# A selective-scan layer with a ternary-weight FFN on one core: centred tile in SBUF, three shared side banks, and work orders written out for the first and last steps

## The chip, the core and the metric

The kernel runs on one core of one Trainium2 chip. The metric is the device time of one launch in microseconds (us), the median of the runs. Engines are named PE (TensorE), DVE (VectorE), ACT (ScalarE), POOL (GpSimd) and SP (SyncE, which here only issues DMAs).

## The reference, cut to what matters

32 sequences of 256 tokens with 128 features. Everything is float32.

```python
x = x0 + ssm(layernorm(x0))
out = x + ffn(layernorm(x))

def ssm(x):                                   # x: [32, 256, 128]
    u = silu(conv3(x, conv_w))                # three taps along the tokens
    B, C = split(u @ W_bc + b_bc)             # 16 states each
    dt = softplus((u @ W_dt + b_dt) @ W_dtp + b_dtp)
    h[t] = exp(A * dt[t]) * h[t-1] + B[t] * x[t] * dt[t]   # per feature and state, A = -exp(A_log)
    return sum_n(C[t] * h[t]) + x * Dcoeff

def ffn(x):                                   # w1: 512 x 128, w2: 128 x 512, both quantised to -1, 0, 1
    h = gelu(layer_norm(x, g1, b1) @ tern(w1).T + b1)
    return layer_norm(h, g2, b2) @ tern(w2).T + b2
```

## The kernel before

Features lie on the 128 partitions and tokens on the free axis. The 8192 tokens are cut into 17 chunks: the first and the last hold one sequence (256 tokens), the 15 between hold two (512). A chunk passes three parts.

**Front** (functions with `front_`, `convolve`, `silu`, `pre`, `softplus`, `time_step`, `time_z`, `fill_C`, `copy_C`): PE centres the tile with a matrix (`front_center`, L646), ACT squares it, PE averages the squares (L652), ACT makes the reciprocal root as Ln and Exp (`rstd_f`, L360, L362), POOL multiplies the uncentred tile with it (`xr`, L274). As that tile isn't centred, the centring is folded into the three convolution matrices and the skip matrix (`conv_c`, made at the start from `diag` by L617 and L495), and once more PE centres `xr` for the product x·dt (`center_z`, L678), which DVE multiplies with dt straight from PSUM (`time_z`, L540). SP then copies the pair (dt, x·dt) of `drive_in` into `rep` with 16 DMAs (`replicate`, L209), so that each group of 32 features lies four times over the partitions, once for each of four states.

**Scan.** The 16 states are worked off in 4 units of 4. For each unit PE spreads B (`spread_B`, L684), DVE forms the driven term (`drive`, L568) and runs the recurrence (`scan`, L579), ACT makes the decays (`decays`, four ACTIVATEs at L347), POOL multiplies with C (`gate`, L288), and PE sums the states into `y_ps` (`sum_states`, L701).

**Back and tail** (`residual` L548, `back_`, `first` L726, `gelu` L407, `squares`, `hidden_sums`, `tail_`, `second` L755, `clamp` L553, `tail_scale` L559, `result`): the second layer norm, the FFN, its inner layer norm and the sum.

PSUM has eight banks: four hold `driven`, one `y_ps`, three are `side[0..2]`, through which all other products of PE pass. `side[0]` is for `spread_B` alone; the other products share `side[1]` and `side[2]`. `freed(...)` names the instruction whose reading frees a bank.

There is no scheduler. Each engine runs a loop over steps `s`, in which it works on several chunks at once: in step `s` the scan is at chunk `s`, the front at `s+2`, the back at `s-1`, the tail at `s-2` or `s-3`. In the first and the last steps `live(c)` only drops what has no chunk. ACT's activation tables are loaded where a function needs another set; the loop names one load (L458), the compiler puts in the others (rows with ACT_TABLE_LOAD at L347, L367, L407).

In this document "unit (c, i)" is unit i of chunk c, and T(c) is the moment at which `scan(c, 0)` ends.

## Time and profile before

| | us |
|---|---|
| median of 3 runs (lowest, highest) | 581.84 (581.73, 582.51) |
| the profiled execution's own time | 582.53 |
| its span, first to last instruction | 580.7 |
| busy: PE, DVE, ACT, POOL | 515.5, 489.4, 483.0, 398.5 |

All four engines are busy most of the span and none all of it. So the shares do not say what bounds the kernel: that is read from one step of the steady part (about 31.4 us), and the start and the end of the program are read apart from it. A row of the timeline gives start, duration, engine, line, operation, tiles, and in brackets the idle time before it with what ended it.

### The profile page before, as it was taken

Reading aid. Unit: us, or ns where it says so; the run is one execution under the profiler, and the core shown is the slowest. Engines: PE = TensorE matmul, PEld = TensorE weight load, DVE = VectorE, ACT = ScalarE, POOL = GpSimd, SP = SyncE. Lnnn points to the kernel's source line nnn. Section 1 sums busy time; section 2 is a strip of 40 time slices with the busy share of each in tenths; the row PEclk is TensorE's granted clock in tenths of the full one; section 3 lists DMA queues with packets and bytes.
Section 4 is the critical chain, followed back from the end, with each engine's and each line's share of the span. In section 5 each row is a group of like instructions: output and inputs, shape, how many; then the busy total and the mean of one; then the engine's idle time right before and its main releaser. Section 6 shows DMA issues by size and latency. Waiting matters only on the chain.

```text
span 580.7 us, 6001 instructions
## 1 busy us (share of the span) xinstructions
PE 515.5 (89%) x1734; PEld 190.2 (33%) x1734; DVE 489.4 (84%) x249; ACT 483.0 (83%) x702; POOL 398.5 (69%) x174
## 2 busy tenths in 40 slices
PE   6868659889999999999999999999999999978975
PEld 3433213323333333333232333333333323322333
DVE  4537898979999999999999999998999999998610
ACT  3456787989999999999999999999999989876753
POOL 2106576767778687977777777868797878877730
PEclk9998798989999999999999999999999999999997
DMA  3136671817264553728091826355462818151000
GB/s 106 40 86 157 161 180 26 197 32 178 77 154 109 122 150 89 183 55 217 21 220 33 202 71 163 110 126 146 93 170 56 198 24 206 34 129 53 1 24 21
DMA packets 30527, 64.19 MB, mean 111 GB/s; under 512 B 6296, under 2 KB 8096, under 8 KB 30496
## 3 DMA queue, kind: packets, MB, share of 16 engines
q1 hardware_dynamic: 30496, 63.82, 44.4%
q8 instruction: 14, 0.23, 0.2%
q14 instruction: 17, 0.14, 0.1%
HBM read 9.27 MB, written 4.19 MB: 23 GB/s over the span
## 4 chain that ended last, share of the span: by engine, by line
PE 55%; ACT 15%; issue 13%; DVE 8%; POOL 4%; SPq 3%; DMA 1%; POOLq 0%; DVEq 0%
PE y_ps L701 8%; PE side L684 8%; PE side L660 7%; ACT decay L347 6%; PE side L726 5%; PE side L736 4%; SPq L209 3%; DVE state L579 3%; ACT L407 3%; ACT L347 3%; POOL state L288 3%; PE side L678 3%; DVE driven L568 2%; PE side L652 2%; PE side L708 2%
## 5 line engine op out<-in xcount | busy, mean ns | idle before, releaser
L288 POOL TENSOR_TENSOR state<-state,C_rep 128x2048 f32<-128x2048 f32 (+1 forms) x68 | 291.0, 4281 | 35.3 <-DVE state L579 35.3
L579 DVE TENSOR_TENSOR_SCAN state<-decay,driven 128x2048 f32<-128x2048 f32 (+1 forms) x68 | 283.2, 4165 | 3.2 <-ACT decay L347 1.9
L568 DVE SCALAR_TENSOR_TENSOR driven<-side,consts,rep 128x2048 f32<-128x2048 f32 (+1 forms) x68 | 151.7, 2231 | 22.7 <-PE side L684 16.6
L347 ACT ACTIVATE decay<-rep,neg_a 128x510 f32<-128x510 f32 (+1 forms) x272 | 166.2, 683 | 0.2
L726 PE MATMUL side<-x2r,w1c 128*128 128x512 f32 (+1 forms) x136 | 69.0, 613 | 27.3 <-ACT hid L407 18.8
L684 PE MATMUL side<-u,consts 128*128 128x512 f32 (+1 forms) x136 | 69.2, 591 | 4.1 <-DVE driven L568 4.1
L701 PE MATMUL y_ps<-state,gather 128*32 128x512 f32 (+1 forms) x544 | 65.9, 580 | 0.2 <-POOL state L288 0.2
L755 PE MATMUL side<-hid,w2c 128*128 128x512 f32 (+1 forms) x136 | 58.8, 577 | 0.0
L294 POOL TENSOR_TENSOR x2r<-x,rstd_b 128x512 f32<-128x512 f32 (+1 forms) x17 | 20.7, 1217 | 55.1 <-ACT rstd_b L399 55.1
L407 ACT ACTIVATE hid<-side,bias 128x512 f32<-128x512 f32 (+1 forms) x68 | 43.2, 660 | 17.0 <-PE side L726 16.8
L281 POOL TENSOR_TENSOR drive_in<-relu_pre,soft_pre 128x512 f32<-128x512 f32 (+1 forms) x17 | 20.5, 1205 | 53.0 <-ACT soft_pre L379 53.0
L660 PE MATMUL side<-xr,conv_c 128*128 128x512 f32 (+1 forms) x102 | 48.0, 610 | 2.6 <-POOL xr L274 1.6
L726 PEld LDWEIGHTS side<-x2r,w1c 128*128 128x128 f32 x136 | 23.8, 194 | 69.3 <-ACT hid L407 35.9
L684 PEld LDWEIGHTS side<-u,consts 128*128 128x128 f32 x136 | 26.5, 198 | 38.6 <-issue 28.4
L755 PEld LDWEIGHTS side<-hid,w2c 128*128 128x128 f32 x136 | 26.7, 197 | 29.2 <-issue 28.2
L274 POOL TENSOR_TENSOR xr<-xf,rstd_f 128x512 f32<-128x512 f32 (+1 forms) x17 | 20.5, 1207 | 19.4 <-ACT rstd_f L362 18.2
L553 DVE TENSOR_SCALAR var_t<-side 128x512 f32<-128x512 f32 (+1 forms) x17 | 11.2, 659 | 25.0 <-PE side L750 25.0
L413 ACT ACTIVATE hid_sq<-hid 128x2048 f32<-128x2048 f32 (+1 forms) x17 | 30.8, 1810 | 0.2
L307 POOL TENSOR_TENSOR ob<-ob,t 128x512 f32<-128x512 f32 (+1 forms) x17 | 20.6, 1213 | 14.5 <-DVE t L559 14.5
L660 PEld LDWEIGHTS side<-xr,conv_c 128*128 128x128 f32 x102 | 19.6, 204 | 30.9 <-issue 25.7
L678 PE MATMUL side<-xr,center 128*128 128x512 f32 (+1 forms) x34 | 20.6, 692 | 10.0 <-ACT soft_pre L375 10.0
L701 PEld LDWEIGHTS y_ps<-state,gather 128*32 128x32 f32 x544 | 12.6, 109 | 47.0 <-issue 44.5
(113 smaller groups left out, 643.3 us busy)
## 6 DMA issues: line engine op xcount, KB each, us to landing
rep<-drive_in SPq DMA_DIRECT2D x240, 128.0 KB, 2.4
C_rep<-c_sb SPq DMA_DIRECT2D x60, 256.0 KB, 4.7
xf<-xT SPq DMA_DIRECT2D x15, 256.0 KB, 3.5
xb<-xT SPq DMA_DIRECT2D x15, 256.0 KB, 4.1
outT<-ob SPq DMA_DIRECT2D x15, 256.0 KB, 2.7
rep<-drive_in SPq DMA_DIRECT2D x32, 64.0 KB, 2.0
C_rep<-c_sb SPq DMA_DIRECT2D x8, 128.0 KB, 2.7
consts<-cols SPq DMA_DIRECT2D x1, 512.0 KB, 4.0
```

The costliest lines, as they stand in the source:

```text
L288: g.tensor_tensor(h, h, wide(C_rep[:, c % 2, i], c).unsqueeze(1).broadcast_to([P, JS, width(c)]), ALU.mult).then_inc(s_gate, 1)
L347: last = a.activation(starts(groups(decay[:, n % DECAYS], c)[:, j]), starts(wide(rep[:, c % 2, j], c)), ACT.Exp, scale=neg_a[:, JS * i + j ...
L407: a.activation(wide(hid[:, k], c), wide(side[FIRST_BANK[k]], c), ACT.Gelu, bias=bias1[:, k:k + 1]).then_inc(s_gelu, 1)
L413: a.activation(hid_sq[:, :, 0:width(c)], hid[:, :, 0:width(c)], ACT.Square).then_inc(s_hsq, 1)
L568: v.scalar_tensor_tensor(groups(driven, c), wide(side[0], c).unsqueeze(1).broadcast_to([P, JS, width(c)]), col("bB")[:, i:i + 1], rep[:, c ...
L579: v.tensor_tensor_scan(state[:, n % STATES, 0:size], decay[:, n % DECAYS, 0:size], driven[:, 0:size], 0.0, ALU.mult, ALU.add).then_inc(s_s ...
L660: last = mm(seqs(wide(side[2], c)), conv_c[:, n], inner(c, n), start=(n == 0), stop=(n == 2))
L678: mm(seqs(wide(side[1], c)), center[:, :], inner(c), start=True, stop=True).then_inc(s_z, 1)
L684: mm(wide(side[0], c), col("wB")[:, i * P:(i + 1) * P], wide(u[:, c % 2], c), start=True, stop=True).then_inc(s_B, 1)
L701: last = mm(wide(y_ps[LANES * j:LANES * (j + 1)], c), gather[:, :], groups(state[:, n % STATES], c)[:, j], start=False, stop=(i == UNITS - ...
L726: mm(wide(side[FIRST_BANK[k]], c), w1c[:, k * P:(k + 1) * P], wide(x2r, c), start=True, stop=True).then_inc(s_first, 1)
L755: last = mm(wide(side[1], c), w2c[:, k], hid[:, k, 0:width(c)], start=(k == 0), stop=(k == HC - 1))
```

## The change

1. ACT copies the centred tile from PSUM to a new SBUF tile `xc` (`front_copy`), and POOL scales `xc`. So `xr` is centred: the convolution and skip matrices are the plain diagonal ones (`conv_d`), the fold at the start is gone, and so is `center_z`. x·dt becomes a POOL multiply of two SBUF tiles.
2. B's products no longer have a bank of their own: units 0 to 3 use side banks 2, 2, 1, 1, and all products are spread anew over the three banks. Each waits by name for the last reader of its bank.
3. The front runs one step earlier (chunk `s+3`), and the order inside a step is new on every engine. The first steps (through chunk 0's units) and the last are written out.
4. The three table loads of a step are named. The last of them and `front_rstd` stand under `if live(s + 3)`.
5. For chunk 0, SP issues 8 of the 16 replicating DMAs and ACT the other 8.
6. The setup's constants are made in another order and in `driven`'s banks.

The tile copied and scaled, and what POOL and ACT get:

```diff
-FIRST_BANK = (2, 1, 2, 1)
+FIRST_BANK = (0, 1, 2, 0)
+SPREAD_BANK = (2, 2, 1, 1)
...
+                for j in range(JS if c else JS // 2):
+                    replicate_group(sp, c, j)
...
-                g.tensor_tensor(inner(c), seqs(wide(xf[:, c % 2], c)), seqs(wide(rstd_f, c)),
-                                ALU.mult).then_inc(s_xr, 1)
+                g.tensor_tensor(inner(c), seqs(wide(xc, c)), seqs(wide(rstd_f, c)), ALU.mult).then_inc(s_xr, 1)
...
+            def time_z(c):
+                pool.wait_ge(s_dt, c + 1)
+                pool.wait_ge(s_xr, c + 1)
+                g.tensor_tensor(seqs(drive_in[:, width(c):2 * width(c)]), inner(c), seqs(wide(drive_in, c)),
+                                ALU.mult).then_inc(s_dtx, 1)
...
+            def front_copy(c):
+                act.wait_ge(s_cen, c + 1)
+                wait(act, s_xr, c)
+                a.copy(wide(xc, c), wide(side[1], c)).then_inc(s_xc, 1)
...
-            def center_z(c, s):
-                pe.wait_ge(s_xr, c + 1)
-                freed((s + 2, s_abs, 1, 1))
-                mm(seqs(wide(side[1], c)), center[:, :], inner(c), start=True, stop=True).then_inc(s_z, 1)
```

POOL's steady step:

```diff
+            for s in range(1, n_chunks - 1):
+                time_z(s + 1)
+                gate(s, 0)
+                back_scale(s - 1)
+                gate(s, 1)
+                gate(s, 2)
+                gate(s, 3)
+                if live(s + 3):
+                    front_scale(s + 3)
                 if live(s + 2):
...
+                    time_step(s + 2)
+                result_base(s - 1)
                 if live(s - 2):
...
+                    result(s - 2)
```

ACT, from the first steps' list, and its steady step:

```diff
+            front_rstd(1)
+            softplus(0)
+            copy_C(0)
+            replicate_first_chunk()
+            front_square(2)
+            act.preload_act_table_set(SILU)
+            silu(1)
+            act.preload_act_table_set(EXP_LN)
+            softplus(1)
+            decays(0, 0)
...
+                    copy_sums(s - 2)
+                decays(s, 0)
                 if live(s - 2):
                     mean_square(s - 2)
...
+                softplus(s + 1)
+                decays(s, 1)
+                copy_C(s + 1)
...
+                    front_square(s + 3)
+                    front_copy(s + 3)
+                back_square(s - 1)
+                decays(s, 2)
+                back_rstd(s - 1)
+                decays(s, 3)
+                act.preload_act_table_set(GELU)
+                gelu(s - 1)
+                squares(s - 1)
                 if live(s + 2):
+                    act.preload_act_table_set(SILU)
                     silu(s + 2)
...
+                if live(s + 3):
                     act.preload_act_table_set(EXP_LN)
+                    front_rstd(s + 3)
```

PE, from the first steps' list, and its steady step:

```diff
+            spread_B(0, 0, (s_lnf, 2))
+            pre(1, (s_u, 2))
+            constant_products()
+            fill_C(1, (s_abs, 2))
+            front_var(2, (s_drive, 1))
+            front_center(3, (s_xc, 3))
+            spread_B(0, 1, (s_lnf, 3))
...
+                    tail_var(s - 2, latest((s - 2, s_m2, 1, 1), (s - 1, s_drive, UNITS, 4)))
+                fill_C(s + 1, latest((s + 1, s_abs, 1, 1)))
+                sum_states(s - 1, 3)
+                spread_B(s, 1, latest((s, s_drive, UNITS, 1)))
...
+                    front_center(s + 3, latest((s - 2, s_clamp, 1, 1), (s - 1, s_drive, UNITS, 4)))
+                back_center(s - 1, latest((s + 1, s_c, 1, 1)))
+                skip_term(s)
+                spread_B(s, 2, latest((s + 3, s_xc, 1, 1), (s - 2, s_clamp, 1, 1), (s - 1, s_drive, UNITS, 4)))
+                back_var(s - 1, latest((s - 1, s_sq2, 1, 1)))
...
+                    second(s - 2, latest((s, s_drive, UNITS, 2)))
+                sum_states(s, 0)
+                first(s - 1, 0, latest((s - 1, s_ln2, 1, 1)))
+                first(s - 1, 1, latest((s, s_drive, UNITS, 3)))
+                first(s - 1, 2, latest((s - 2, s_t1, 1, 1), (s, s_drive, UNITS, 2)))
+                first(s - 1, 3, latest((s - 1, s_gelu, HC, 1)))
+                spread_B(s, 3, latest((s - 1, s_gelu, HC, 2)))
...
+                    convolve(s + 2, latest((s - 1, s_gelu, HC, 4)))
...
+                    front_var(s + 3, latest((s - 1, s_gelu, HC, 3)))
+                hidden_sums(s - 1, latest((s, s_drive, UNITS, 4)))
+                spread_B(s + 1, 0, latest((s + 3, s_lnf, 1, 1), (s - 1, s_gelu, HC, 3)))
+                sum_states(s, 1)
+                tail_mean(s - 1, latest((s - 1, s_sumsc, 1, 1)))
...
+                    pre(s + 2, latest((s + 2, s_u, 1, 1), (s - 1, s_gelu, HC, 4)))
```

`latest(...)` gives the first of its entries whose chunk exists, as `freed` did. The last steps of DVE, ACT, POOL and PE are lists in the same manner.

DVE in a steady step, before, from the end of a chunk's first scan (`driven` is L568, `state` L579, `drive_in` the product x·dt, `x` the residual, `var_t` the clamp, `t` the tail's scaling):

```order
L540 TENSOR_TENSOR drive_in<-side,drive_in 128x512
L548 TENSOR_TENSOR x<-y_ps,xb 128x512
L568 SCALAR_TENSOR_TENSOR driven<-side,consts,rep 128x2048
L579 SCALAR_TENSOR_TENSOR state<-decay,driven 128x2048
L568 SCALAR_TENSOR_TENSOR driven<-side,consts,rep 128x2048
L553 TENSOR_SCALAR var_t<-side 128x512
L579 SCALAR_TENSOR_TENSOR state<-decay,driven 128x2048
L568 SCALAR_TENSOR_TENSOR driven<-side,consts,rep 128x2048
L559 TENSOR_TENSOR t<-side,rstd_t 128x512
```

The same place now (`driven` L690, `state` L701, `var_t` L675, `x` L670, `t` L681):

```order
L675 TENSOR_SCALAR var_t<-side 128x512
L670 TENSOR_TENSOR x<-y_ps,xb 128x512
L690 SCALAR_TENSOR_TENSOR driven<-side,consts,rep 128x2048
L701 SCALAR_TENSOR_TENSOR state<-decay,driven 128x2048
L690 SCALAR_TENSOR_TENSOR driven<-side,consts,rep 128x2048
L681 TENSOR_TENSOR t<-side,rstd_t 128x512
L701 SCALAR_TENSOR_TENSOR state<-decay,driven 128x2048
```

`drive_in` has left DVE, and the clamp stands where it was, ahead of the residual.

ACT in a steady step, before, from the silu of chunk s+2 (`u`) to the squares of chunk s-1:

```order
L367 ACT_TABLE_LOAD
L367 ACTIVATE u<-side 128x512
L347 ACT_TABLE_LOAD
L347 ACTIVATE decay<-rep,neg_a 128x2x255 x4
L407 ACT_TABLE_LOAD
L407 ACTIVATE hid<-side,bias 128x512 x4
L458 ACT_TABLE_LOAD
L413 ACTIVATE hid_sq<-hid 128x2048
```

The same work now, from the gelu (`hid`) to the front's reciprocal root of chunk s+3:

```order
L546 ACT_TABLE_LOAD
L472 ACTIVATE hid<-side,bias 128x512 x4
L478 ACTIVATE hid_sq<-hid 128x2048
L550 ACT_TABLE_LOAD
L432 ACTIVATE u<-side 128x512
L553 ACT_TABLE_LOAD
L425 ACTIVATE rstd_f<-side,eps_f 128x512
```

Three loads stand in a step where there were four; the squares run under gelu's tables.

ACT around the decays of chunk 15, before:

```order
L374 ACTIVATE relu_pre<-side,b_pre 128x256
L375 ACTIVATE soft_pre<-side,b_pre 128x256
L377 ACTIVATE soft_pre<-soft_pre 128x256
L379 ACTIVATE soft_pre<-soft_pre 128x256
L418 COPY sums<-side 128x512
L347 ACTIVATE decay<-rep,neg_a 128x2x255 x4
L385 ACTIVATE c_sb<-side,consts 128x256
```

The same place now, the first step after the last `front_rstd`:

```order
L483 COPY sums<-side 128x512
L405 ACT_TABLE_LOAD
L405 ACTIVATE decay<-rep,neg_a 128x2x255 x4
L488 ACTIVATE mean_sq<-side 128x512
L439 ACTIVATE relu_pre<-side,b_pre 128x256
L440 ACTIVATE soft_pre<-side,b_pre 128x256
L442 ACTIVATE soft_pre<-soft_pre 128x256
L444 ACT_TABLE_LOAD
L444 ACTIVATE soft_pre<-soft_pre 128x256
L405 ACT_TABLE_LOAD
L405 ACTIVATE decay<-rep,neg_a 128x2x255 x4
L450 ACTIVATE c_sb<-side,consts 128x256
```

With no named load of the joint Ln and Exp set ahead of it, each change between Ln and Exp has a load of its own from here on; two more stand at each `tail_rstd` and `back_rstd` until the next named EXP_LN load at L570.

## Rows read from the trace of the kernel before

**Rows 1.** Windows: stretch, length, busy by engine, granted clock, DMA share, GB/s.

```profile
62.00:64.00 2.00, 1.03 (x2) 0.55 (x3) 2.00 (x1) 1.94 (x4) 0.00 (x0) 0.50 0.68 196
...
257.00:288.40 31.40, 30.12 (x101) 10.29 (x100) 29.50 (x14) 29.09 (x42) 24.66 (x10) 1.00 0.51 126
```

**Rows 2.** Timeline of DVE, one steady step.

```profile
255.66 0.69 DVE L540 TENSOR_TENSOR drive_in<-side,drive_in 128x512 f32<-128x512 f32 x1
256.37 0.69 DVE L548 TENSOR_TENSOR x<-y_ps,xb 128x512 f32<-128x512 f32 x1
256.98 2.35 DVE L568 SCALAR_TENSOR_TENSOR driven<-side,consts,rep 128x2048 f32<-128x2048 f32 x1
259.37 4.42 DVE L579 TENSOR_TENSOR_SCAN state<-decay,driven 128x2048 f32<-128x2048 f32 x1
263.89 2.36 DVE L568 SCALAR_TENSOR_TENSOR driven<-side,consts,rep 128x2048 f32<-128x2048 f32 x1
267.07 0.69 DVE L553 TENSOR_SCALAR var_t<-side 128x512 f32<-128x512 f32 x1 [0.82 <-PE side L750]
...
272.19 2.36 DVE L568 SCALAR_TENSOR_TENSOR driven<-side,consts,rep 128x2048 f32<-128x2048 f32 x1
274.45 0.68 DVE L559 TENSOR_TENSOR t<-side,rstd_t 128x512 f32<-128x512 f32 x1
275.05 4.41 DVE L579 TENSOR_TENSOR_SCAN state<-decay,driven 128x2048 f32<-128x2048 f32 x1
280.15 2.36 DVE L568 SCALAR_TENSOR_TENSOR driven<-side,consts,rep 128x2048 f32<-128x2048 f32 x1 [0.69 <-PE side L684]
```

**Rows 3.** Groups by line.

```profile
L418 ACT COPY sums<-side 128x512 f32<-128x512 f32 (+1 forms) x17 | 9.3, 546 | 3.5 <-PE side L736 3.5
L281 POOL TENSOR_TENSOR drive_in<-relu_pre,soft_pre 128x512 f32<-128x512 f32 (+1 forms) x17 | 20.5, 1205 | 53.0 <-ACT soft_pre L379 53.0
```

**Rows 4.** Timeline of all engines, one steady step.

```profile
239.16 3.60 PE L755 MATMUL side<-hid,w2c 128*128 128x512 f32 x8
...
241.27 2.56 ACT L347 ACTIVATE decay<-rep,neg_a 128x510 f32<-128x510 f32 x4
...
243.84 1.28 ACT L407 ACT_TABLE_LOAD   x1
245.13 1.26 ACT L407 ACTIVATE hid<-side,bias 128x512 f32<-128x512 f32 x2
...
256.83 4.53 POOL L288 TENSOR_TENSOR state<-state,C_rep 128x2048 f32<-128x2048 f32 x1
```

**Rows 5.** Timeline of all engines, the start.

```profile
5.71 1.19 PE L652 MATMUL side<-sq_f,avg_d 128*128 128x256 f32 x2 [1.40 <-ACT sq_f L355]
...
10.70 2.93 PE L660 MATMUL side<-xr,conv_c 128*128 128x256 f32 x6 [0.85 <-DVE conv_c L495]
...
21.96 0.42 DVE L540 TENSOR_TENSOR drive_in<-side,drive_in 128x256 f32<-128x256 f32 x1
...
22.41 10.13 SPq L209 DMA_DIRECT2D rep<-drive_in  x16
...
23.83 1.91 PE L626 MATMUL driven<-hid_sq,center 128*128 128x512 f32 x2
...
30.90 0.69 DVE L529 COPY w1c<-driven 128x512 f32<-128x512 f32 x1 [8.52 <-PE y_ps L633]
...
38.72 2.29 DVE L579 TENSOR_TENSOR_SCAN state<-decay,driven 128x1024 f32<-128x1024 f32 x1 [1.93 <-ACT decay L347]
...
60.52 4.42 DVE L579 TENSOR_TENSOR_SCAN state<-decay,driven 128x2048 f32<-128x2048 f32 x1
```

**Rows 6.** Timeline of all engines, the end.

```profile
505.62 0.40 DVE L540 TENSOR_TENSOR drive_in<-side,drive_in 128x256 f32<-128x256 f32 x1
...
564.86 0.84 ACT L407 ACTIVATE hid<-side,bias 128x256 f32<-128x256 f32 x2
...
567.04 1.28 ACT L458 ACT_TABLE_LOAD   x1
```

642 lines of the change are left out of this document (360 added, 282 removed).

## The prediction

> **What bounds the kernel now.** The busy shares of the page (89, 84, 83 and 69%) name nobody, so I read windows first: one step of the steady part is 31.40 us, with PE busy 30.12, DVE 29.50, ACT 29.09 and POOL 24.66 [rows 1]. A full stretch of PE overlaps itself (eight matmuls of `second` count 3.60, about 0.43 from one start to the next [rows 4]), so its 30.12 is no floor. Then DVE's own timeline, where no end is modelled [rows 2]: a drive starts, 2.39 later its scan (256.98 to 259.37), 4.52 later the next drive (263.89). A pair costs 6.91, four pairs 27.64. Between them stand four small instructions: x·dt 0.71 (255.66 to 256.37), residual 0.61, and clamp and tail scaling, each slipped in between a drive and its scan, where it adds 0.47 (272.19 to 275.05 is 2.86, against 2.39). That makes 29.90; the two idle times in brackets, 0.82 for the clamp's product and 0.69 for B's product, give 31.4. So DVE is the bound, and 1.5 us a step are waits for PE.
>
> I cut the span at T(1) and T(15). T(1) = 60.52 + 4.42 = 64.9 [rows 5]. T(15) is where the x·dt of chunk 16 starts, 505.6 [rows 6]. The rest to 580.7 is 75.1. Three terms then: 64.9, 440.7 (14 steps), 75.1.
>
> **The steady step.** DVE loses x·dt and keeps three small instructions. The clamp moves between the first scan and the residual, where such an instruction costs 0.71 and not 0.47. Floor: 27.64 + 0.71 + 0.61 + 0.47 = 29.43 us.
>
> ACT gains a copy, which the trace does not show; the nearest row is the PSUM copy at L418, 0.55 [rows 3], and with its start overlapped it could be 0.46. It loses one of four loads of 1.28 [rows 4]. 29.09 + 0.55 - 1.28 = 28.4, with some 0.3 of gaps 28.7. POOL gains one multiply of two SBUF tiles, 1.2 to 1.3 like L281 [rows 3], 24.66 + 1.27 = 25.9. PE loses `center_z`, two matmuls. So DVE stays the bound, ACT 0.7 behind it. Whether DVE gets there depends on its waits, so I laid one step out from these durations, with T(s) = 0.
>
> - DVE: clamp to 0.7, residual to 1.3, drive 1 at 1.3, drive 2 at 8.2, drive 3 at 15.6, drive (s+1, 0) at 22.5, its scan 24.9 to 29.4.
> - ACT: `tail_rstd` waits for the clamp, starts at 1.45; front square, copy and back square to 4.3; decays 2 to 6.7; `rstd_b` to 8.1; decays 3 to 10.7; load; gelu from 11.9 to 14.5; squares to 16.4; load, silu, load, `rstd_f` to 20.9; sums; decays (s+1, 0) end at 23.8, needed at 24.9; softplus to 26.8; decays (s+1, 1); `copy_C`.
> - POOL: gate 3 of a step can't start before its scan ends at 22.4 and takes 4.53 [rows 4]; behind it stand five small ones, 6.6 together, so the next gate 0 starts about 4.4 after T, ends at 8.9, and `back_scale` follows to 10.2. Gate 1 then ends at 14.7, before scan 2 does (15.5): POOL has caught up.
> - PE: `front_center` waits for the clamp until 1.4 (a bubble of some 2 us, its queue behind it: `back_center`, skip, B 2, `back_var`, `second`, to 9.2); the state sums; first 0 at 10.3, first 3 after gelu 0 at 12.9; B 3 ends at 14.7, needed at 15.6; the convolution waits for the last gelu, 14.6 to 17.2; the sums wait for drive 3; B (s+1, 0) waits for the Ln of `rstd_f` (20.3) and ends at 21.2, needed at 22.5.
>
> No wait reaches DVE, but the margins are about 1 us each (B 3 0.9, B 0 1.3, decays 0 1.1). SP's 16 DMAs [rows 5] start when x·dt is ready at 4.4 and have landed at 16.7, 5 us early; the four other transfers of the step go ahead of them in time that SP has. So 29.43 it is. Steps 1 and 2 have smaller or no small instructions (28.1 and 28.9). Fourteen steps: 28.1 + 28.9 + 12 x 29.43 = 410. Upper bound: the waits of today stay, 1.5 a step, 431. Lower: 410, DVE has nothing else to shed. I take 410, near which all the laid-out margins lie.
>
> **The start.** Before, x·dt of chunk 0 stood at 21.96 on DVE behind the quantisation, and SP issued its 16 DMAs for 10.13 after it [rows 5]. Matmuls at the start have durations of the low level: a 256-wide product 1.19, a 512-wide 1.91. Now: convolution 0 from about 9.2, as PE first centres chunk 1, to 12.1 (2.93 [rows 5]); silu, load, `rstd_f` of chunk 1, softplus to 17.3; POOL multiplies twice, x·dt at 18.9. Two queues issue 8 DMAs each, 5.05, to 23.9, landed near 26. But ACT issues too and only then goes on: square, load, silu 1 (26.2), load. PE has been idle some 4 us, and in such a place the granted clock fell to 0.50, the 1.2 GHz level (62 to 64 us [rows 1]). So `pre(1)` takes 2 us, softplus 1 ends at 31.0, decays (0, 0) at 32.7. Behind `pre(1)` on PE stand the constants' products, 7.0 (23.83 to 30.86, the end from 30.90 of DVE's copy [rows 5]), to 35.3; `finish_constants` 2.0, which now stands ahead of scan (0, 0): it starts at 37.4, against 38.72. From there the units of chunk 0 follow PE (B 1 behind the front's products, 41.5) and then DVE: scan (0, 3) ends at 52.4, while `silu(2)` and its loads hold decays (1, 0) until 54.6. Scan (1, 0) ends at 59.2. T(1) = 59.3, 5.6 earlier.
>
> Bounds: the issue of a DMA on ACT isn't in the trace; SP's 0.63 each is the nearest row. If it costs ACT nothing and PE stays at the high level, T(1) is 54; if the two queues issue no faster than one, 5 us later, 64. I take 59.3.
> The Trainium skill (DMA: Bandwidth & Descriptors, "Issuing engines are not separate DMA queues") says that starting DMAs on several engines saves only the sequencer's time, usually little beside the transfer; here the row says that this time is what counts, 10.13 of some 12. By the page's "usually small" the two queues would give nothing and the sum would be 5 us higher.
>
> **The end.** Here a gain is lost. `front_rstd` and with it the named EXP_LN load end with step 13. From the decays of chunk 15 on, ACT has a load at each change between Ln and Exp (the order of ACT shows them): 18 loads from the squares of chunk 13 to the end, where there were 10. Eight more by 1.28 = 10.3 us of ACT. In step 15 they fit into ACT's free places (no front there): decays (15, 1) and (15, 3) end 1.7 and 2.1 before their scans. Decays (16, 0) are 0.9 late; the mean square of chunk 14 ends at 28.6 after T(15), so the clamp that DVE has ahead of drive (16, 1) ends at 31.2 and not 26.7; `rstd_b` of chunk 15 ends at 40.3 for four loads, and POOL's gates (16, 1) to (16, 3) stand behind its `back_scale`: they end at 48.8. The residual of chunk 16 is at 50, the first gelu of chunk 16 at 60. Before it was at 564.86 - 505.6 = 59.3 [rows 6]. From there 15.8 to the end, less the load ahead of the squares, 1.28 [rows 6]: 14.5. Term: 74.5. Without the extra loads the same layout gives 67.5. Bounds 71 and 79 (the first where the loads hit only idle time, the second with PE at the low level after the gaps).
> The Trainium skill (ScalarE: Activation LUTs, "What ACT_TABLE_LOAD costs") puts a drain of 1.38 beside the 1.28 of each load. The trace does not agree: decays start at 241.27, the load at 243.84 and the gelu at 245.13 [rows 4], so 1.29 is all. By the page's drain the eight extra loads would cost 11 more in the end.
>
> **The sum.** 59.3 + 410 + 74.5 = 543.8 of span. The profiled execution took 582.5 for a span of 580.7, so 1.8 around it: 545.6. It lay 0.7 over the median of the runs. I say 545 us, against 581.84.
>
> **Rivals.**
> 1. The margins of 1 us don't hold. A B product or the decays come late once or twice a step, since three banks serve all products and every one names the last reader. For it: before, a bank of its own for B and still 0.69 of wait; ACT is within 0.7 of DVE. Against it: the layout. With 0.4 to 1.2 of wait a step the 14 steps take 416 to 427: 551 to 562, say 556.
> 2. The start and end go better: T(1) 55 and an end of 71: 538. For it: PE is busier before 16 us than it was and may reach its high level. Against: ACT issues DMAs and stands between.
> 3. Slower: POOL's queue turns round. `time_step(s+2)` waits for softplus on ACT, and behind it stand both results, x·dt, gate 0 and `back_scale`. It has 1.5 us to spare (softplus at 26.8, POOL there at 28.4). If softplus came 5 us or more later, gate 0, x2r and the gelu would come 3.5 later, and B 3 (0.9 to spare) would hold DVE for 2.6 a step. From 2.6 on (37 over 14 steps) nothing is gained: 582 and up, 590 with the start's bound of 64.
> 4. The change doesn't do what it says in the steady part, that is the compiler puts further loads into each step. The order of ACT shows three, so this holds for the last steps alone, and is in the sum.
>
> **How the numbers follow.** Forecast 0.60, with a range of its own of 540 to 551. Rival 1 0.23, rival 2 0.12, rival 3 0.04; 0.01 for a gain that everything eats up exactly. The range 537 to 559 holds the forecast, rival 2's middle and most of rival 1. What this kernel's measurement can tell from no change is about 0.2%, 1.2 us. Faster 0.95, within it 0.01, slower 0.04.
>
> **What would show it.** Steps: scan (s, 0) ends 29.4 apart, with no bracket of over 0.1 on a DVE row; the clamp directly behind the first scan. ACT: three loads a step and 65 in all. Start: the first replicated chunk landed near 26, scan (0, 0) near 37, T(1) near 59. End: 74 us from T(15), with loads at `tail_rstd` and `back_rstd`, and the residual of chunk 16 near T(15) + 50. Wrong if a steady step shows DVE waiting for PE or ACT by over 0.3, if T(1) is off by over 4, or if the end is under 70.

## The result, and the profile after

| | before | after |
|---|---|---|
| median (lowest, highest), us | 581.79 (577.7, 582.51), 4 runs | 538.65 (537.18, 540.99), 4 runs |
| profiled execution, its span | 582.53, 580.7 | 540.99, 539.2 |
| T(1) | 64.9 | 59.1 |
| 14 steps, T(1) to T(15) | 440.7 | 407.3 |
| a steady step | 31.40 | 29.14 |
| T(15) to the end | 75.1 | 72.8 |

The ratio is 0.928, with a 95% interval of 0.922 to 0.933. Forecast was 545.

The page's busy row and one steady step of the kernel after, as windows (length, then PE, PE's weight loads, DVE, ACT, POOL, granted clock, DMA share, GB/s); it answers to [rows 1]:

```profile
PE 491.1 (91%) x1698; PEld 182.5 (34%) x1698; DVE 478.0 (89%) x231; ACT 480.4 (89%) x713; POOL 417.0 (77%) x191
```

```profile
345.21:374.35 29.14, 28.72 (x106) 9.97 (x98) 28.70 (x11) 28.11 (x42) 25.71 (x11) 1.00 0.55 131
```

DVE's timeline in a steady step after, the counterpart of [rows 2]:

```profile
407.83 0.67 DVE L675 TENSOR_SCALAR var_t<-side 128x512 f32<-128x512 f32 x1
408.41 0.68 DVE L670 TENSOR_TENSOR x<-y_ps,xb 128x512 f32<-128x512 f32 x1
409.01 2.35 DVE L690 SCALAR_TENSOR_TENSOR driven<-side,consts,rep 128x2048 f32<-128x2048 f32 x1
411.39 4.42 DVE L701 TENSOR_TENSOR_SCAN state<-decay,driven 128x2048 f32<-128x2048 f32 x1
415.92 2.36 DVE L690 SCALAR_TENSOR_TENSOR driven<-side,consts,rep 128x2048 f32<-128x2048 f32 x1
418.19 0.68 DVE L681 TENSOR_TENSOR t<-side,rstd_t 128x512 f32<-128x512 f32 x1
...
432.64 4.42 DVE L701 TENSOR_TENSOR_SCAN state<-decay,driven 128x2048 f32<-128x2048 f32 x1
436.97 0.67 DVE L675 TENSOR_SCALAR var_t<-side 128x512 f32<-128x512 f32 x1
```

No row has a bracket (an idle time before it), and the step repeats at 29.14 or 29.15 eleven times. The clamp (L675) stands directly behind the first scan, ahead of the residual (L670). It did not stand there before: there it came behind the second drive, inside the pair of drive and scan [rows 2]. From here T(c) is taken as the scan's start plus 4.33, where the next row starts (432.64 to 436.97).

The start after, all engines (it answers to [rows 5]):

```profile
19.32 5.40 SPq L196 DMA_DIRECT2D rep<-drive_in  x8
19.33 5.11 ACTq L196 DMA_DIRECT2D rep<-drive_in  x8
...
26.44 1.29 DVE L690 SCALAR_TENSOR_TENSOR driven<-side,consts,rep 128x1024 f32<-128x1024 f32 x1 [4.03 <-DMA rep<-drive_in]
...
27.19 1.19 PE L812 MATMUL side<-u,w_pre 128*128 128x512 f32 x1 [4.64 <-ACT u L432]
...
36.10 0.69 DVE L656 COPY w1c<-driven 128x512 f32<-128x512 f32 x1 [8.37 <-PE driven L783]
...
37.75 2.29 DVE L701 TENSOR_TENSOR_SCAN state<-decay,driven 128x1024 f32<-128x1024 f32 x1
```

Its granted clock, as windows:

```profile
26.00:28.00 2.00, 0.81 (x1) 0.50 (x2) 1.29 (x1) 1.97 (x3) 0.00 (x0) 0.50 0.78 168
30.00:32.00 2.00, 2.00 (x9) 1.48 (x7) 0.00 (x0) 1.94 (x4) 0.06 (x1) 0.50 0.00 0
```

The transfer is there at 26.4. But PE gets `u` of chunk 1 only after 4.64 of idle time, because ACT was issuing DMAs for 5.11, and then PE runs at 0.50 (the 1.2 GHz level). The constants (L656 waits 8.37 for PE's products), not the transfer, release the first scan.

The end after (it answers to [rows 6]):

```profile
469.75 2.05 PE L844 MATMUL side<-x,center 128*128 128x512 f32 x2 [2.39 <-ACT c_sb L450]
...
478.69 0.69 DVE L681 TENSOR_TENSOR t<-side,rstd_t 128x512 f32<-128x512 f32 x1 [1.82 <-PE side L884]
...
480.43 1.27 POOL L325 TENSOR_TENSOR x2r<-x,rstd_b 128x512 f32<-128x512 f32 x1 [6.30 <-ACT rstd_b L464]
...
486.94 2.36 DVE L690 SCALAR_TENSOR_TENSOR driven<-side,consts,rep 128x2048 f32<-128x2048 f32 x1 [3.23 <-PE side L822]
...
516.74 0.42 DVE L670 TENSOR_TENSOR x<-y_ps,xb 128x256 f32<-128x256 f32 x1 [4.06 <-PE y_ps L837]
...
527.53 1.83 ACT L472 ACTIVATE hid<-side,bias 128x256 f32<-128x256 f32 x4 [0.36 <-PE side L855]
```

### The profile page after: what moved, and what is told of

Read it like the earlier page. It is cut to its first block, busy times and chain, and to the rows that moved or that the text cites. A ratio compares the mean times of both kernels' runs of the same rounds, so it can differ in the third digit from the quotient of the medians.

```text
span 539.2 us, 5989 instructions
## 1 busy us (share of the span) xinstructions
PE 491.1 (91%) x1698; PEld 182.5 (34%) x1698; DVE 478.0 (89%) x231; ACT 480.4 (89%) x713; POOL 417.0 (77%) x191
## 4 chain that ended last, share of the span: by engine, by line
DVE 50%; issue 25%; PE 8%; POOL 8%; ACT 6%; ACTq 1%; DMA 1%; DVEq 0%; SPq 0%; POOLq 0%
DVE state L701 30%; DVE driven L690 17%; POOL state L319 5%; ACT decay L405 2%; DVE t L681 2%; DVE x L670 1%; PE side L865 1%; PE side L855 1%; ACTq L196 1%; PE y_ps L837 1%; DMA consts<-cols 1%; POOL drive_in L306 1%; PE side L822 1%; PE side L884 1%; POOL drive_in L311 1%
## 5 line engine op out<-in xcount | busy, mean ns | idle before, releaser
L701 DVE TENSOR_TENSOR_SCAN state<-decay,driven 128x2048 f32<-128x2048 f32 (+1 forms) x68 | 283.3, 4167 | 2.2 <-ACT decay L405 0.5
L690 DVE SCALAR_TENSOR_TENSOR driven<-side,consts,rep 128x2048 f32<-128x2048 f32 (+1 forms) x68 | 151.7, 2231 | 15.5 <-PE side L822 6.2
L822 PE MATMUL side<-u,consts 128*128 128x512 f32 (+1 forms) x136 | 73.1, 621 | 6.1 <-ACT rstd_f L425 3.6
L837 PE MATMUL y_ps<-state,gather 128*32 128x512 f32 (+1 forms) x544 | 69.3, 583 | 4.2 <-POOL state L319 4.0
L855 PE MATMUL side<-x2r,w1c 128*128 128x512 f32 (+1 forms) x136 | 62.6, 599 | 8.8 <-POOL x2r L325 5.5
L804 PE MATMUL side<-xr,conv_d 128*128 128x512 f32 (+1 forms) x102 | 46.3, 592 | 0.1
L822 PEld LDWEIGHTS side<-u,consts 128*128 128x128 f32 x136 | 24.2, 200 | 51.8 <-issue 28.8
L300 POOL TENSOR_TENSOR xr<-xc,rstd_f 128x512 f32<-128x512 f32 (+1 forms) x17 | 21.0, 1234 | 21.2 <-ACT rstd_f L427 21.2
L837 PEld LDWEIGHTS y_ps<-state,gather 128*32 128x32 f32 x544 | 10.8, 108 | 54.1 <-issue 36.0
L804 PEld LDWEIGHTS side<-xr,conv_d 128*128 128x128 f32 x102 | 19.5, 201 | 28.3 <-issue 27.3
L332 POOL TENSOR_SCALAR ob<-x,const 128x512 f32<-128x512 f32 (+1 forms) x17 | 25.4, 1493 | 0.0
L790 PE MATMUL side<-xf,center 128*128 128x512 f32 (+1 forms) x34 | 19.9, 671 | 3.6 <-DMA xf<-xT 3.1
```

The lines of the kernel that those rows point to most:

```text
L690: v.scalar_tensor_tensor(groups(driven, c), wide(side[SPREAD_BANK[i]], c).unsqueeze(1).broadcast_to([P, JS, width(c)]), col("bB")[:, i:i + ...
L701: v.tensor_tensor_scan(state[:, n % STATES, 0:size], decay[:, n % DECAYS, 0:size], driven[:, 0:size], 0.0, ALU.mult, ALU.add).then_inc(s_s ...
L804: last = mm(seqs(wide(side[0], c)), conv_d[:, n], inner(c, n), start=(n == 0), stop=(n == 2))
L822: mm(wide(side[SPREAD_BANK[i]], c), col("wB")[:, i * P:(i + 1) * P], wide(u[:, c % 2], c), start=True, stop=True).then_inc(s_B, 1)
L837: last = mm(wide(y_ps[LANES * j:LANES * (j + 1)], c), gather[:, :], groups(state[:, n % STATES], c)[:, j], start=False, stop=(i == UNITS - ...
L855: mm(wide(side[FIRST_BANK[k]], c), w1c[:, k * P:(k + 1) * P], wide(x2r, c), start=True, stop=True).then_inc(s_first, 1)
```

## The experiments

Eleven variants, and the kernel after once more. All but e5 are the kernel after with an edit; e5 is the kernel before with one. "T(2)", "step", "T(15)" and "end" (T(15) to the last instruction) are of the profiled execution. The start differs from one execution to the next, and the end in part too, as e0 and what follows it tell. The variants were measured in four series: e1 to e4; e0, e5, e6, e8; e9 to e11; e12. Across series only the ratios are strictly comparable.

| | median (lowest, highest) | ratio to before, 95% | T(2) | step | T(15) | end |
|---|---|---|---|---|---|---|
| before | | | 98.0 | 31.40 | 505.6 | 75.1 |
| after | 538.65 (537.2, 541.0) | 0.922 to 0.933 | 87.8 | 29.14 | 466.4 | 72.8 |
| e0 after again | 538.85 (537.3, 540.4) | 0.924 to 0.932 | 87.3 | 29.14 | 465.9 | 72.7 |
| e1 named loads | 531.32 (530.9, 534.8) | 0.910 to 0.919 | 84.0 | 29.14 | 462.3 | 66.8 |
| e2 one queue | 535.96 (534.5, 536.6) | 0.917 to 0.924 | 82.3 | 29.14 | 460.6 | 73.0 |
| e3 fourth load | 548.66 (547.7, 549.7) | 0.939 to 0.946 | 85.6 | 30.12 | 475.6 | 71.8 |
| e4 x·dt on DVE | 559.69 (557.0, 561.2) | 0.957 to 0.965 | 89.0 | 30.03, 30.52 | 482.5 | 74.7 |
| e5 tile alone | 580.34 (577.6, 585.1) | 0.996 to 1.002 | 92.3 | 31.57 | 499.7 | 76.1 |
| e6 joined | 530.45 (530.3, 531.7) | 0.910 to 0.917 | 82.4 | 29.14 | 460.9 | 67.9 |
| e8 fillers | 537.30 (535.2, 540.3) | 0.920 to 0.930 | 82.2 | 29.14 | 460.5 | 72.9 |
| e9 residual twice | 548.08 (544.9, 549.5) | 0.941 to 0.948 | 83.6 | 29.74 | 469.9 | 73.2 |
| e10 no clamp | 543.22 (538.5, 546.3) | 0.928 to 0.942 | 81.1 | 29.62 | 463.6 | 73.1 |
| e11 joined, fillers | 527.25 (526.5, 527.8) | 0.905 to 0.911 | 81.3 | 29.14 | 459.7 | 65.2 |
| e12 last | 528.82 (527.5, 529.2) | 0.905 to 0.911 | 80.9 | 29.14 | 459.4 | 67.8 |

### What gave the gain of a step: e5, e9, e4

**The tile alone (e5).** The kernel before, its banks and orders kept:

```diff
-seqs(wide(xf[:, c % 2], c)), seqs(wide(rstd_f, c))
+seqs(wide(xc, c)), seqs(wide(rstd_f, c))
...
                 if live(s + 1):
                     time_step(s + 1)
+                    time_z(s + 1)          # POOL
...
                     front_square(s + 2)
+                    front_copy(s + 2)      # ACT
...
-                if live(s + 1):
-                    time_z(s + 1)          # DVE
```

> The kernel before with one part of the change: the centred tile is copied to SBUF by ACT, scaled by POOL from there, and x*dt is made by POOL from SBUF, so that DVE has 11 operations in a step in place of 12 and PE one product less. The bank for the B products alone and the common order stay. Theory A (DVE's rows bound the step, and what it sheds is gained whatever the banks are): x*dt's 0.71 and the 0.3 hidden before it go, a step of 30.4 in place of 31.40, and some 568 us. Theory B (with one bank for B the drives wait for a B product that waits for the drive before it, and these waits grow by what DVE sheds): the step stays at 31.4 and the brackets at the drives grow by 0.7 to 1.0; 582 us, or up to 587 if the 1.27 on POOL delay the gates.

Theory B in its number. DVE has one operation less, and the step is 31.57 and not 30.4. DVE's timeline in e5, and the product of PE that averages the front's squares, in e5 and then in the kernel before:

```profile
275.72 4.42 DVE L588 TENSOR_TENSOR_SCAN state<-decay,driven 128x2048 f32<-128x2048 f32 x1
280.09 0.69 DVE L557 TENSOR_TENSOR x<-y_ps,xb 128x512 f32<-128x512 f32 x1
...
291.82 0.69 DVE L562 TENSOR_SCALAR var_t<-side 128x512 f32<-128x512 f32 x1 [1.85 <-PE side L752]
...
304.90 2.36 DVE L577 SCALAR_TENSOR_TENSOR driven<-side,consts,rep 128x2048 f32<-128x2048 f32 x1 [0.69 <-PE side L686]
```

```profile
287.77 1.10 PE L659 MATMUL side<-sq_f,avg_d 128*128 128x512 f32 x2 [0.58 <-ACT xc L369]
```

```profile
263.02 1.10 PE L652 MATMUL side<-sq_f,avg_d 128*128 128x512 f32 x2
```

The clamp's wait was 0.82 before [rows 2] and is 1.85 here, 1.03 more; the drive's 0.69 is unchanged. From the first scan to the residual there are 4.37 here (275.72 to 280.09) and were 5.22 before (251.15 to 256.37), so x·dt had cost 0.85 and not 0.71: before, it started 4.51 after its scan (255.66), at the moment at which POOL's dt ended (254.36 + 1.27 = 255.63), a wait that shows no bracket. These 0.85, and 0.17 by which the step grew, make up the 1.03.

So what DVE shed went into one wait for PE. But e5 does not only take work off DVE. Its copy of the tile on ACT stands ahead of the product that averages the squares, and that product now waits 0.58 for it; before, it had no bracket. The clamp's product stands on PE behind it, so up to 0.58 of the 1.03 can be the copy's. What taking x·dt off DVE would give without the copy was not measured.

**The banks and orders with a twelfth operation (e9).**

```diff
+                v.tensor_tensor(wide(spare[:, c % 2], c), wide(y_ps, c), wide(xb[:, c % 2], c), ALU.add)
                 v.tensor_tensor(wide(x2[:, c % 2], c), wide(y_ps, c), wide(xb[:, c % 2], c), ALU.add).then_inc(s_x2, 1)
```

> The changed kernel with one operation more on DVE in each step: the residual's sum of y_ps and xb is made a second time, into a tile that nobody reads. It costs what x*dt cost DVE before (one operand from PSUM, 128x512), without another product on PE and without a bank. It parts the gain per step: theory A (the banks and the orders gave most of it, DVE's fewer rows the rest): a step of 29.14 + 0.6 = 29.75, T(15) 8 to 9 us later and some 547 us, which is still 1.65 per step better than before. Theory B (with DVE back at twelve rows the old waits for B and tail_var come back): a step above 30.5 and 558 us or more.

Theory A to the hundredth: 29.74, and no bracket on a DVE row of a steady step. With as many DVE operations as before, everything else in the change gives 31.40 - 29.74 = 1.66 of the 2.26 per step; shedding the operation gives 0.60. "Everything else" is the banks and orders, and with them the fourth table load that ACT lost: e3 below puts one back, and the step grows by 0.98. No run parts the two.

**x·dt back on DVE, from the SBUF tile (e4).**

```diff
+            def time_z(c):                 # DVE
+                dve.wait_ge(s_dt, c + 1)
+                dve.wait_ge(s_xr, c + 1)
+                v.tensor_tensor(seqs(drive_in[:, width(c):2 * width(c)]), inner(c), seqs(wide(drive_in, c)), ALU.mult)
...
                 scan(s, 0)
+                time_z(s + 1)
                 if live(s - 2):
                     clamp(s - 2)
```

> The changed kernel with the product x.dt back on DVE, behind the first scan of a step, both inputs from SBUF. Theory A (DVE is the bound and the product costs it 0.6 us a step): a step takes 29.7, 8 to 10 us slower. Theory B (a DVE multiply of two SBUF tiles stands still while POOL runs a multiply that reads SBUF): the product waits for a POOL gate of 4.5 us in many steps, or a gate for it, and rows of 0.69 grow to several us; 20 us slower or more. The Trainium skill (SBUF, State Buffer) describes such an exclusive port; theory B is what it would do here.

Timeline of DVE and POOL in e4, in a step of 30.52 and in one of 30.03:

```profile
268.89 1.29 POOL L306 TENSOR_TENSOR drive_in<-relu_pre,soft_pre 128x512 f32<-128x512 f32 x1
270.15 1.57 POOL L326 TENSOR_SCALAR ob<-x,const 128x512 f32<-128x512 f32 x1
270.21 1.18 DVE L659 TENSOR_TENSOR drive_in<-xr,drive_in 128x512 f32<-128x512 f32 x1 [0.18 <-POOL drive_in L306]
...
300.67 2.10 POOL L326 TENSOR_SCALAR ob<-x,const 128x512 f32<-128x512 f32 x1
300.72 0.69 DVE L659 TENSOR_TENSOR drive_in<-xr,drive_in 128x512 f32<-128x512 f32 x1 [0.17 <-POOL drive_in L306]
```

Neither theory exactly. In the steps of 30.52, x·dt took 1.18 and POOL's operation beside it its usual 1.57. In those of 30.03, x·dt took 0.69, as with one operand in PSUM [rows 2], and POOL's took 2.10. So one of the two loses about 0.5 and the other nothing, and only DVE's loss lengthens the step. The 0.3 by which even the short steps exceed e9's fit a start 0.27 late, since x·dt waits for POOL's dt (4.60 behind its scan's start, 265.61 to 270.21, and not 4.33). In all, x·dt costs 0.89 or 1.38 of step from two SBUF operands, where it had cost 0.85 with one in PSUM. On POOL it costs the step nothing that shows.

### How far the next bound is: e3, e10

**One more table load (e3).**

```diff
                 gelu(s - 1)
+                act.preload_act_table_set(EXP_LN)
                 squares(s - 1)
```

> The changed kernel with one more table load in each step, between the gelu and the squares (75 loads instead of 65). Theory A (ACT is 0.5 to 0.7 us a step behind DVE as the next bound): a step goes from 29.14 to between 29.8 and 30.8, DVE shows waits for decays or for B's products, 8 to 20 us slower. Theory B (ACT has room for 1.28 us): a step stays within 0.1 of 29.14, at most 2 us slower.

ACT and PE in e3:

```profile
370.59 1.28 ACT L548 ACT_TABLE_LOAD   x1
...
371.88 1.91 ACT L478 ACTIVATE hid_sq<-hid 128x2048 f32<-128x2048 f32 x1
...
377.75 1.13 PE L823 MATMUL side<-u,consts 128*128 128x512 f32 x2 [1.51 <-ACT rstd_f L425]
```

Theory A. 1.28 more on ACT cost 0.98 a step (30.12), so ACT had 0.3 to give. PE's B product now waits 1.51 for `rstd_f`, against some 0.2 in the kernel after, as the layout of the prediction would have it for a later ACT.

**One operation less on DVE (e10).**

```diff
-                a.activation(wide(rstd_t, c), wide(var_t, c), ACT.Ln).then_inc(s_lnt, 1)
+                a.activation(wide(rstd_t, c), wide(side[1], c), ACT.Ln, bias=eps_f[:, 0:1]).then_inc(s_lnt, 1)
...
-                    clamp(s - 2)
```

> The changed kernel with one operation less on DVE in each step: the clamp is left out (the maximum of the variance with 0 is not taken, EPS is added as the bias of ACT's Ln, which reads the bank itself). Theory A (DVE's rows alone set the step of 29.14, and the next bound is as far as the busy sums say, 28.70 on ACT): a step of 28.5 to 28.7, T(15) 6 to 9 us earlier, some 531 us. Theory B (ACT, with its 28.70 and its waits for the first products, is in the same ring already): a step of 29.0 to 29.14 with brackets at DVE's drives that take the 0.6 freed, and 538 us.

Both theories fall: the step grew to 29.62. (The 28.70 named there is DVE's busy time; ACT's is 28.11, plus brackets of 0.59.) PE's bank is now freed by ACT's Ln, not by DVE's clamp. Rows of DVE, PE and ACT in e10:

```profile
316.78 0.69 DVE L670 TENSOR_TENSOR x<-y_ps,xb 128x512 f32<-128x512 f32 x1 [0.54 <-PE y_ps L827]
317.81 2.36 DVE L685 SCALAR_TENSOR_TENSOR driven<-side,consts,rep 128x2048 f32<-128x2048 f32 x1 [0.34 <-PE side L812]
...
318.31 1.10 PE L780 MATMUL side<-xf,center 128*128 128x512 f32 x2 [0.54 <-ACT rstd_t L493]
...
319.44 0.60 ACT L413 ACTIVATE sq_f<-side 128x512 f32<-128x512 f32 x1 [0.62 <-PE side L780]
```

ACT waits 0.62 for PE's centring, PE waits 0.54 for ACT's Ln, and as ACT's other rows stand one behind the other, this looks like a ring of the two that sets the step (read from the rows, not tested). DVE's 0.60 turned into brackets and 0.48 more was lost. The median is 4.4 above e0's (of another series, and both spread over several us). So e10 does not show how far the next bound is, since it moved the bank's release as well. By e3, ACT and PE are some 0.3 behind DVE at 29.14.

### The end: e1

```diff
+                act.preload_act_table_set(EXP_LN)
                 if live(s + 3):
-                    act.preload_act_table_set(EXP_LN)
                     front_rstd(s + 3)
```

> The changed kernel with the EXP_LN load named in steps 14 and 15 too: 55 table loads instead of 65, all ten of them behind the squares of chunk 13. Theory A (the loads of the last steps stand on the path: in step 15 they push the gelu of chunk 14 and with it the product B (15, 3), and after it the reciprocal roots that hold POOL's gates): T(15) stays near 466.4, the two waits of DVE in step 15 (1.82 and 3.23) go, the first gelu of chunk 16 comes some 8 us earlier than the 61.1 after T(15), the whole is 6 to 9 us faster. Theory B (ACT had idle time for them, the end hangs on DVE's scans and PE's products): at most 2 us faster.

Theory A: the median is 7.3 us lower. DVE's timeline of e1, for the two rows with 1.82 and 3.23 above:

```profile
472.69 0.68 DVE L681 TENSOR_TENSOR t<-side,rstd_t 128x512 f32<-128x512 f32 x1
...
477.80 2.36 DVE L690 SCALAR_TENSOR_TENSOR driven<-side,consts,rep 128x2048 f32<-128x2048 f32 x1
```

Both waits are gone. T(15) to the end is 66.8 against 72.8, so the line is worth 6.0 there. The rest of the 7.3 is the start, where the code is the same. The first gelu of chunk 16 comes 6.0 sooner (T(15) + 55.1 against 61.1), not 8. The same code of the end took 67.9 in e6 and 65.2 in e11, so the 6.0 is uncertain by more than 1.

### The start: e0, e2, e8, e6, e11, e12

**The same kernel again (e0).**

> The changed kernel once more, unchanged, beside the runs that follow. Theory A (the start is not the same from run to run, since the granted clock of TensorE between 16 and 38 us is not): the median is again between 537 and 541 and the second step begins between 84 and 88 us, with the steps at 29.14 and the end at 72.8 as before. Theory B (the 87.8 of the profile is the kernel's own): 87.8 again within 0.3.

Theory A for the median; the profile alone (T(2) 87.3 against 87.8) would not have told. Of the eight runs of the kernel after, four have a mean granted clock of 0.981 and take 537.2 to 537.8, the others have 0.961 or 0.967 and take 539.6 to 541.0. Both profiles are of the latter kind. e1 has the same code in the start, and in its profile, with a granted clock of 1.00 from 32 us where the kernel after has 0.50, T(1) is 55.0 and T(2) is 84.0.

**One queue (e2).**

```diff
-                for j in range(JS if c else JS // 2):
+                for j in range(JS):
...
-            replicate_first_chunk()
```

> The changed kernel with all 16 replicating DMAs of chunk 0 on SP, none on ACT. Theory A (the constants' products on PE, which wait behind the silu of chunk 1 on ACT, hold scan (0, 0), not the replicated tile): the tile lands 5 us later (31.5), but ACT goes on 5 us earlier, so the constants are ready near 32 and scan (0, 0) starts at 34 to 35 instead of 37.75; 2 to 3 us faster. Theory B (the landing of the tile is the path, as the two queues suggest): 4 to 5 us slower.

Theory A. The start of e2 (behind the removed line all line numbers are one lower):

```profile
19.02 10.11 SPq L196 DMA_DIRECT2D rep<-drive_in  x16
...
23.03 0.60 ACT L432 ACTIVATE u<-side 128x512 f32<-128x512 f32 x1 [2.30 <-PE side L803]
...
30.69 1.29 DVE L689 SCALAR_TENSOR_TENSOR driven<-side,consts,rep 128x1024 f32<-128x1024 f32 x1 [8.59 <-DMA rep<-drive_in]
...
33.52 2.29 DVE L700 TENSOR_TENSOR_SCAN state<-decay,driven 128x1024 f32<-128x1024 f32 x1
```

The transfer lands 4.3 later, and the first scan starts 4.2 sooner: silu of chunk 1 stands at 23.03 and not at 26.45, PE has no gap there, and the constants are done while the transfer still runs. Part of the 5.5 between the two values of T(2) is the clock: against e1's profile, two queues with PE at 1.00 from 32 us, it is 1.7.

**Fillers in PE's gap (e8).** Four products nobody reads:

```diff
+            for n in range(4):
+                mm(driven[:, 2 * CHUNK:3 * CHUNK], center[:, :], conv_d[:, :, :].rearrange("p n q -> p (n q)"), start=True, stop=True)
             pre(1, (s_u, 2))
```

> The changed kernel with four products of 512 columns more on PE, whose result nobody reads, in the place where PE stands 4.6 us waiting for silu(1) while ACT issues DMAs. Theory A (the granted clock of 0.50 from 26 to 38 us follows from that idle stretch): pre(1) and the constants' products run at the upper level, 4.6 us in place of 8.9 from pre(1) to the end of the constants; scan(0,0) at 34 in place of 37.75, the second step at 84 and some 535 us. Theory B (the clock falls there whatever PE does): rows of 1.9 for a product of 512 columns as before, the second step at 87.8 and 539 us, or 1 to 2 more if the four products delay pre(1).

Theory A in the profile, but the times don't settle it. There the clock is 1.00 from 14 to 40 us, `pre(1)` takes 1.10, the constants are done at 31.1 and scan (0, 0) starts at 32.83. T(2) is 82.2, as in e2: with PE at the high level throughout, two queues are no worse than one. But the clock was at 1.00 from 16 us already, ahead of the fillers, where it was 0.50 in the kernel after; and of four runs two had a clock of 0.984 (535.2, 535.8), two 0.968 to 0.970 (538.8, 540.3). The interval overlaps e0's.

**Joined (e6)**: e1 and e2, and `finish_constants()` one line up, ahead of `drive(0, 0)`.

> The changed kernel with three edits: the table of Exp and Ln loaded by name in the last steps too, chunk 0 replicated by SP's queue alone, and the constants finished on DVE ahead of the first drive, where DVE waits for the transfer anyway. Theory A (the three add up): the second step begins at 82.3 - 1.5 = 80.8, steps of 29.14, T(15) 459.2, an end of 66.8, 526.0 + 1.8 in the profile and a median of 526 to 528. Theory B (in the start it is ACT or the transfer that the first steps wait for, so that DVE's 1.5 earlier only becomes waiting): the second step at 82.3, 529 to 530.

Theory B. Scan (0, 0) starts at 31.65, 1.9 sooner than in e2, and T(2) is 82.4, as in e2. The gain became a wait for PE. The median is 530.45, and the end took 67.9 where e1's took 66.8. **With three more fillers (e11)** in PE's gap ahead of `front_var(2)`:

```diff
             fill_C(1, (s_abs, 2))
+            pe.wait_ge(s_dve, SETUP_ALL)
+            for n in range(3):
+                mm(driven[:, 2 * CHUNK:3 * CHUNK], center[:, :], conv_d[:, :, :].rearrange("p n q -> p (n q)"), start=True, stop=True)
             front_var(2, (s_drive, 1))
```

> The joined kernel (table by name in the last steps, one queue for chunk 0, constants finished ahead of the first drive) with three products of 512 columns more on PE while it waits for the first drive. Theory A (the 1.5 us that the joined kernel won at scan(0,0) were lost again because PE stood idle for 4.14 us and was granted 0.50 from 32 to 40 us, so that drive(0,1) waited 2.47 for its B product): the granted clock stays at 1.00 there, the wait at drive(0,1) falls below 1.0, the second step begins 1.5 to 2 us earlier than the joined kernel's 78.06 minus 2.39 of its scan's start, and the median is 528.5 to 529. Theory B (it is not the clock): no change, 530.5.

(The 78.06 is the start of scan (2, 0) in e6; it is 76.93 in e11.) PE and DVE in e6:

```profile
31.76 2.05 PE L795 MATMUL side<-sq_f,avg_d 128*128 128x512 f32 x2 [4.14 <-DVE driven L689]
...
36.40 1.29 DVE L689 SCALAR_TENSOR_TENSOR driven<-side,consts,rep 128x1024 f32<-128x1024 f32 x1 [2.47 <-PE side L821]
```

and in e11:

```profile
29.88 2.84 PE L905 MATMUL driven<-conv_d,center 128*128 128x512 f32 x6 [0.91 <-DVE w2c L659]
32.56 1.02 PE L795 MATMUL side<-sq_f,avg_d 128*128 128x512 f32 x2
...
35.10 1.29 DVE L689 SCALAR_TENSOR_TENSOR driven<-side,consts,rep 128x1024 f32<-128x1024 f32 x1 [1.13 <-PE side L821]
```

Theory A, with 1.1 in place of 1.5 to 2, and a wait of 1.13 where one below 1.0 was expected: the granted clock from 32 to 36 us is 1.00 where e6 has 0.50, the same product takes 1.02 and not 2.05, and drive (0, 1) waits 1.3 less. Here all four runs lie below all four of e6. Of the 3.9 us between the two profiled spans, though, 1.1 is in the start and 2.8 in the end, where the code is the same. There PE's clock fell in e6 (0.54 from 480 to 485 us) and not in e11 (1.00). The first product after PE's wait in e6:

```profile
478.75 1.93 PE L864 MATMUL side<-hid,pick_sum 128*32 128x512 f32 x8 [3.62 <-DVE driven L689]
```

So the fillers are shown to be worth 1.1, and the rest of the difference is not shown to be theirs.

**Two more products at 13 us, and `back_rstd(LAST)` ahead of `tail_rstd(LAST - 1)` (e12).**

> The joined kernel with its three products (527.25) and two edits more: two such products also at 13 us, where PE waits 2.6 us for soft_pre(0), and in the last steps ACT makes rstd(16) ahead of the last-but-one rstd of the second norm, so that it waits for no clamp first. Theory A (the granted clock of 0.50 from 15 to 20 us comes from that idle stretch as well, and DVE's clamp holds ACT 0.5 before the last gelus): convolve(1) takes 2.8 in place of 4.4, the second step begins about 1 us earlier (76), the first gelu of chunk 16 follows T(15) 0.5 sooner, and the median is 525.5 to 526. Theory B (chunk 0's transfer alone sets the start, since its first drive waits for the transfer and for nothing else): the second step at 76.9 whatever the clock, and 526.7 by the end alone.

(Its "second step" is the start of scan (2, 0).) Theory B on the start: the clock is 1.00 from 12 to 42 us, convolution 1 takes 2.77 (4.44 in e11), and scan (2, 0) starts at 76.58, only 0.35 sooner, because the first drive waits 3.02 for the transfer. The swap gives 0.13 between the clamp of chunk 15 and the last gelus; ACT waits 0.99 for PE instead. The median is 528.8, where the theories had 525.5 to 526.7, and the end is 2.6 longer than e11's, though the swap comes only 34 us behind the rows below. PE in e12, then in e11:

```profile
477.30 1.94 PE L864 MATMUL side<-hid,pick_sum 128*32 128x512 f32 x8 [3.62 <-DVE driven L689]
```

```profile
477.63 1.07 PE L864 MATMUL side<-hid,pick_sum 128*32 128x512 f32 x8 [3.62 <-DVE driven L689]
```

The same wait of 3.62, behind which the granted clock fell in e12 (0.60 from 475 to 480), as in e6, and did not in e11 (1.00). What decides it, no run here shows. e11 and e12 can't be told apart beyond that: both are some 0.908 of before, 10 to 11 us under the kernel after.

## Why the prediction was right, and where it was not

The forecast was 545, measured 538.65: inside the range of 537 to 559, but below the forecast's own range of 540 to 551. The sum for the span was 543.8 against 539.2; this 4.6, and 1.6 from the step from span to median, make the 6.3. Term by term:

**The start, right in the profiled execution: T(1) 59.1 against 59.3.** The sequence is the forecast one: transfer there near 26, PE's idle stretch behind ACT's DMAs, `pre(1)` and the constants at the low level, scan (0, 0) at 37.75 (37.4), scan (1, 0) at 54.8. The issue of a DMA costs ACT what it costs SP, 5.11 for 8. The agreement is in part luck: in e1's profile the same code had T(1) at 55.0, more than 4 below the forecast (its own sign of being wrong), with PE at the high level from 32 us. And the choice behind the second queue was priced the wrong way round. The bound "if the two queues issue no faster than one, 5 us later, 64" takes the second queue to be a gain; without it T(2) was 5.5 lower between the profiles and the median 2.7 lower (e2). The clause "ACT issues too and only then goes on" held the mechanism, but nothing was taken back for it. e8, with both queues and no fall of the clock, has T(2) at 82.2 as e2 has 82.3, so the price of the second queue looks to be mostly PE at the low level behind its idle time; e8's times are spread too far to settle that. The Trainium skill (DMA: Bandwidth & Descriptors, "Issuing engines are not separate DMA queues") says that a second issuing engine saves only sequencer time. The rows agree that it saved that (8 DMAs on each in 5.1 and 5.4, against 10.11 for 16), and the price stood on the issuing engine, ACT, and on PE behind it.

**The steps: 407.3 against 410, the mis-sized term.** The floor 27.64 + 0.71 + 0.61 + 0.47 = 29.43 is 29.14: the clamp costs 0.58 behind the first scan (407.83 to 408.41) and not 0.71, and it starts 4.33 and not 4.52 after that scan's start. Both sizes were taken from rows that didn't stand for the new place. The 4.52 is the distance from a scan to a drive; the 4.51 from the scan to x·dt looked the same, but held a wait for POOL's dt without a bracket (e5 has 4.37 there). The 0.71 is x·dt's own. No wait came up, as the layout said, and rival 1 fell; so did rivals 3 and 4, with POOL's gates on time and three loads in a steady step (65 in all, as forecast).

**"So DVE is the bound" of the kernel before: more than the rows gave, though the sum was right.** e5 takes an operation off DVE and gains nothing, since the wait for PE at the clamp grows. That this would be so without e5's copy on ACT is not shown. The forecast had both parts of the change in one floor, so it needed no share for each. Read apart by e9: 1.66 from the banks, the orders and the dropped load, 0.60 from the operation. Nor was ACT "0.7 behind": e3 shows 0.3 of slack.

**The end: 72.8 against 74.5, with two errors against each other.** The extra loads cost 6.0 (e1) where the two layouts had 7.0. "In step 15 they fit into ACT's free places" is wrong: DVE waited 1.82 and 3.23 there, and e1 has neither wait. The 1.82 is for the tail's `second`, whose queue on PE had stood 2.39 for ACT's `c_sb`. The 3.23 is for B of the last unit, which stands behind gelu and PE's first products, and these behind POOL's `x2r`, which waited 6.30 for ACT's `rstd_b`. The residual of chunk 16 (T(15) + 50.3) and the first gelu (61.1) are near the forecast 50 and 60, a little late, and the last piece took 11.7 and not 14.5: the 14.5 was cut from the 15.8 of before, where PE's granted clock was 0.50 from 570 to 575 us.

**The drain.** In e3 the added load starts at 370.59 and the squares at 371.88, 1.29 later. The 1.38 of drain that the Trainium skill (ScalarE: Activation LUTs, "What ACT_TABLE_LOAD costs") adds to each switch of tables is not seen here either.

**From span to median.** The profiled run lay 2.3 over the median, not 0.7. That is the clock in the start: an uncertainty of 3 us that one profile does not show and that no term carried. The median lies between runs with a mean clock of 0.981 (537.2 and 537.8) and runs with 0.961 and 0.967 (541.0 and 539.6). Rival 2 (T(1) 55 and an end of 71, 538) came in by number. In the profiled execution its reason did not hold, T(1) being 59.1; but e1's profile, with the same start and a higher clock, has T(1) at 55.0, so in the faster half of the runs the half of rival 2 that speaks of the start probably held. Those runs have no profile of their own.

## What to carry to other kernels

Before an engine is called the bound because its rows and brackets add up to the step, ask whether the brackets would grow by what it sheds: here moving one operation off it, with a copy put on ACT for that, gave nothing; where no bracket was left, one operation was worth its full 0.60. A step that moves work at the program's start to save a transfer has to be priced on the engine that issues the DMAs and on what PE does meanwhile. And a table load that was named under a condition for another call's sake must be looked for behind the point where the condition ends.
